# Setup of a fused attention and mixture-of-experts kernel laid out anew: context transposed a group ahead, value centrings moved, first pair's maxima spread by matmul

### What is the reference?

```python
q, k, v = layernorm(x), ctx, ctx                       # 8 heads of 32
gates   = concat([q, k, v]) @ [igate_w; fgate_w].T + bias
F       = cumsum(log_sigmoid(fg))                      # along the sequence
log_D   = where(tril, F[:, None] - F[None, :] + ig[None, :], -inf)
m       = max(log_D, axis=-1)
C       = (q @ k.T / sqrt(32)) * exp(log_D - m)
h       = (C / (max(abs(sum(C)), exp(-m)) + 1e-6)) @ v
x       = x + tanh(g0) * per_head_norm(h) * norm_w     # mean and variance of each head
z       = layernorm(x)
logits  = relu(z @ rw1 + rb1) @ rw2 + rb2              # router: two experts and their softmax
x       = x + tanh(g1) * sum of the two experts' relu(z @ ew1 + eb1) @ ew2 + eb2, weighted
```

### What does the change do?

The loads of the second group go ahead of the gate constants. Context chunks are transposed a group ahead of the x chunks, in a fixed order that the semaphore counts follow; the normalised x and its statistics are double-buffered. Three centrings stay in the setup, the fourth stands behind the last gates, and two stand at the end of each of bodies 0 and 1. The scan's input is summed in PSUM by two matmuls (input gates by the identity, log forget gates by a negative triangle) and no longer from a copied difference. For the first pair the maxima are spread by matmuls with identity columns, onto a large number written above the diagonal by another matmul, and the decay reads them from PSUM; the DRAM round trip serves pairs 1 to 7 alone. The product with `normg`, the floors (`nm`) and the split of the router's first weights move into bodies 0 and 1. An Exp of one column stands behind the Ln.

The diff, cut to its core:

```diff
...
+T_ORDER = ((0, 2), (0, 3), (1, 2), (1, 3), (0, 0), (0, 1), (2, 2), (2, 3), (3, 2), (3, 3), (1, 0), (1, 1),
+           (2, 0), (2, 1), (3, 0), (3, 1))
+def copied(g, c):
+    return T_ORDER.index((g, c)) + 1
...
             sp.dma_start(cst_sb[:], cst).then_inc(ident_in, 16)
             load_group(0)
-            for dst, src in ((w_gate, wg), (gate_b, gb.partition_broadcast(P)),
-                             (norm_sb, norm_w.partition_broadcast(P))):
+            load_group(1)
+            for dst, src in ((w_gate, wg), (gate_b, gb.partition_broadcast(P))):
                 sp.dma_start(dst[:], src).then_inc(cst_in, 16)
-            sp.dma_start(g2[:, 0:1], g_x.partition_broadcast(P)).then_inc(cst_in, 16)
-            sp.dma_start(g2[:, 1:2], g_f.partition_broadcast(P)).then_inc(cst_in, 16)
-            for g in range(1, NB // GB):
-                load_group(g)
+            load_group(2)
+            load_group(3)
+            sp.dma_start(tri[:], tri_in).then_inc(tri_in_s, 16)
+            sp.dma_start(norm_sb[:], norm_w.partition_broadcast(P)).then_inc(norm_in, 16)
+            sp.dma_start(g2[:, 0:1], g_x.partition_broadcast(P)).then_inc(norm_in, 16)
+            sp.dma_start(g2[:, 1:2], g_f.partition_broadcast(P)).then_inc(norm_in, 16)
...
-                load_m(0, u)
+                load_m(1, u)
             def body(j):
                 p = j - 2
-                if has(j + 1):
+                if j and has(j + 1):
...
+            def transposes_T(g, *chunks):
+                for c in chunks:
+                    if c < 2:
+                        pe.wait_ge(xn_ready, GB * (g + 1))
+                    else:
+                        pe.wait_ge(ctx_in_s[g], 32)
+                    if g:
+                        pe.wait_ge(qkT_ready, copied(g - 1, c))
+                    for u in range(GB):
+                        src = xn[:, g % 2, u, :] if c < 2 else pairs[:, 2 * g + u // 2, 2 + u % 2, :]
+                        ins = pe.transpose(ps[:, c, u * P:(u + 1) * P], src[:, c % 2 * P:(c % 2 + 1) * P], ident[:])
+                    ins.then_inc(t_done, 1)
...
             def center_v(p):
-                reached(pe, v_ready, p)
+                pe.wait_ge(qkT_ready, copied(p // 2, 3))
+                reached(pe, v_ready, p - 1 if p > 4 else p)
                 for u in range(2):
                     for c in range(2):
-                        ins = pe.matmul(VC[:, u, c * P:(c + 1) * P], qk_of(p, u, 2 + c), cmat[:],
+                        ins = pe.matmul(VC(p)[:, u, c * P:(c + 1) * P], qk_of(p, u, 2 + c), cmat[:],
                                         start=True, stop=True)
                 ins.then_inc(vc_done, 1)
...
+                if b == 0:
+                    pe.wait_ge(d_ready, 2)
+                if u == 0:
+                    pe.wait_ge(v_ready, p + 1)
...
+                if j < 2:
+                    center_v(4 + 2 * j)
+                    center_v(5 + 2 * j)
...
-            for g in range(NB // GB):
-                for c in (2, 3, 0, 1):
-                    transposes_T(g, c)
-                if g:
-                    gates_back(g - 1)
+            def first_maxima(u, part):
+                if part == 0:
+                    if u == 0:
+                        pe.wait_ge(tri_in_s, 16)
+                        pe.wait_ge(far_ready, 1)
+                        pe.wait_ge(gts_ready, 1)
+                    else:
+                        pe.wait_ge(v_ready, 4)
+                    for q in range(2):
+                        pe.matmul(M0[u][:, q, :].rearrange("p (h t) -> p h t", h=4), tri[:, 0, :],
+                                  far_i[:].unsqueeze(1).broadcast_to([P, 4, P]), start=True, stop=False)
                 else:
-                    pe.wait_ge(setup_dve, 1)
-                gates(g)
-                if g:
-                    center_v(2 * g - 2)
-                    center_v(2 * g - 1)
-            gates_back(NB // GB - 1).then_inc(gts_done, 1)
+                    pe.wait_ge(m_ready, 1)
+                    for h in range(NH):
+                        ins = pe.matmul(M0[u][:, h // 4, h % 4 * P:(h % 4 + 1) * P],
+                                        ident[:, NH * u + h:NH * u + h + 1].broadcast_to([P, P]), m_sb[:],
+                                        start=False, stop=(h % 4 == 3))
+                    ins.then_inc(m0_done, 1)
+            transposes_T(0, 2, 3)
+            transposes_T(1, 2, 3)
+            transposes_T(0, 0, 1)
+            center_v(0)
+            transposes_T(2, 2, 3)
+            pe.wait_ge(setup_dve, 1)
+            gates(0)
+            center_v(1)
+            transposes_T(3, 2, 3)
+            transposes_T(1, 0, 1)
+            gates(1)
+            gates_back(0)
+            transposes_T(2, 0, 1)
+            center_v(2)
+            gates(2)
+            transposes_T(3, 0, 1)
+            gates_back(1)
+            gates(3)
+            gates_back(2)
+            gates_back(3).then_inc(gts_done, 1)
+            scores(0, 0)
+            center_v(3)
+            pe.wait_ge(gts_ready, 1)
+            pe.matmul(AT, gts[:, 0, :, :].rearrange("p b h -> p (b h)"), ident[:], start=True, stop=False).then_inc(ig_done, 1)
+            first_maxima(0, 0)
             pe.wait_ge(lf_ready, 1)
-            pe.matmul(FC, triu_incl[:], lf[:].rearrange("p b h -> p (b h)"), start=True, stop=True).then_inc(f_done, 1)
-            pe.wait_ge(a_ready, 1)
-            pe.transpose(AT, a_sb[:].rearrange("p b h -> p (b h)"), ident[:]).then_inc(at_done, 1)
-            center_v(PAIRS - 2)
-            pe.wait_ge(m_ready, 1)
-            reached(pe, v_ready, PAIRS - 1)
+            pe.matmul(AT, lf[:].rearrange("p b h -> p (b h)"), triu_neg[:], start=False, stop=True).then_inc(at_done, 1)
+            pe.matmul(FC, triu_neg[:], lf[:].rearrange("p b h -> p (b h)"), start=True, stop=True).then_inc(f_done, 1)
+            first_maxima(1, 0)
+            first_maxima(0, 1)
+            first_maxima(1, 1)
+            pe.wait_ge(d_ready, 1)
             pe.transpose(MT, m_sb[:], ident[:]).then_inc(mt_done, 1)
-            pe.wait_ge(fm_ready, 1)
-            center_v(PAIRS - 1)
-            pe.wait_ge(v_ready, PAIRS)
             for j in range(BODIES):
...
                 ve.scalar_tensor_tensor(lf[:], f_raw, 0.0, lp[:], ALU.min, ALU.subtract).then_inc(lf_ready, 1)
+                ve.wait_ge(at_done, 1)
+                ve.tensor_tensor_scan(m_sb[:], zeros[:, 0:P], AT, -3.0e38, ALU.add, ALU.max).then_inc(m_ready, 1)
                 ve.wait_ge(f_done, 1)
-                link(ve.tensor_copy(fcum[:], FC))
-                ve.tensor_tensor(a_sb[:], gts[:, :, 0:8], fcum[:].rearrange("p (b h) -> p b h", b=NB),
-                                 ALU.subtract).then_inc(a_ready, 1)
-                ve.wait_ge(at_done, 1)
-                ve.tensor_tensor_scan(m_sb[:], zeros[:, 0:P], AT, -3.0e38, ALU.add, ALU.max).then_inc(m_ready, 1)
-                ve.wait_ge(mt_done, 1)
-                ve.tensor_tensor(fm[:].rearrange("p b h -> p (b h)"), fcum[:], MT, ALU.add).then_inc(fm_ready, 1)
-                ve.wait_ge(nm_ready, 1)
-                ve.tensor_scalar(nm[:], nm[:], EPS_DEN, DEN_MAX, ALU.add, ALU.min).then_inc(nme_ready, 1)
+                link(ve.tensor_copy(fneg[:], FC))
+                ve.tensor_tensor(a_sb[:], gts[:, 0, :, :], fneg[:].rearrange("p (b h) -> p b h", b=NB),
+                                 ALU.add).then_inc(a_ready, 1)
+            def floors(part):
+                if part == 0:
+                    ve.wait_ge(mt_done, 1)
+                    ve.tensor_tensor(fm[:].rearrange("p b h -> p (b h)"), MT, fneg[:], ALU.subtract).then_inc(fm_ready, 1)
+                else:
+                    ve.wait_ge(nm_ready, 1)
+                    ve.tensor_scalar(nm[:], nm[:], EPS_DEN, DEN_MAX, ALU.add, ALU.min).then_inc(nme_ready, 1)
...
+                if j == 0:
+                    floors(0)
+                    ve.wait_ge(tanh_ready, 1)
+                    link(ve.tensor_scalar(normg[:], norm_sb[:], tg[:, 0:1], None, ALU.mult))
+                if j == 1:
+                    ve.wait_ge(nme_ready, 1)
+                    rest_of_rw1()
...
             ve.wait_ge(setup_pool, 6)
+            group_var(0)
             norm_group(0)
             consts(ve)
             for c in range(2):
                 link(ve.tensor_copy(w_gc[:, c, 0:16], w_gate[:, c, :]))
-            ve.wait_ge(tanh_ready, 1)
-            link(ve.tensor_scalar(normg[:], norm_sb[:], tg[:, 0:1], None, ALU.mult))
             ve.tensor_tensor(w_gc[:, 2:4, 0:16], w_gate[:, 2:4, :], w_gate[:, 4:6, :], ALU.add).then_inc(setup_dve, 1)
-            for g in range(1, NB // GB):
-                norm_group(g)
+            group_var(1)
+            group_var(2)
+            norm_group(1)
+            group_var(3)
+            norm_group(2)
+            copy_gates(0)
+            norm_group(3)
+            copy_gates(1)
```

(126 more changed lines are left out.)

60 lines of the change are left out of this document (25 added, 35 removed).

### What does the profiler show before the change?

The page is one execution under the profiler, slowest core; times in us unless marked ns, Lnnn a source line. Parts: engine busy times, 40 slices in busy tenths (PEclk is TensorE's granted clock), DMA queues, the critical chain, the costliest instruction groups (busy, mean ns, idle before and its releaser), DMA issues.

```text
span 512.9 us, 12002 instructions
## 1 busy us (share of the span) xinstructions
PE 430.3 (84%) x3111; PEld 381.5 (74%) x3112; DVE 293.7 (57%) x671; ACT 251.7 (49%) x500; POOL 217.3 (42%) x261
## 2 busy tenths in 40 slices
PE   2885599997999770199997999989989999999970
PEld 2574589886999660077996899978979999999970
DVE  3622266886787757447557644575775554445540
ACT  1345565775576552054475344645743444444430
POOL 1100445366576644413534355434445445445321
PEclk9996556999898995589999999999989999999996
DMA  6902223467212625153524922234212222222210
GB/s 203 277 1 87 84 86 121 170 243 120 87 64 62 204 87 158 36 178 92 137 42 112 277 41 41 41 98 127 41 21 43 40 41 41 41 41 41 32 23 10
DMA packets 44654, 47.34 MB, mean 92 GB/s; under 512 B 16736, under 2 KB 38880, under 8 KB 44496
## 3 DMA queue, kind: packets, MB, share of 16 engines
q1 hardware_dynamic: 30864, 28.32, 18.8%
q0 software_dynamic: 8512, 10.26, 12.0%
q10 hardware_dynamic: 5248, 8.39, 4.9%
HBM read 37.29 MB, written 9.73 MB: 92 GB/s over the span
## 4 chain that ended last, share of the span: by engine, by line
PE 67%; DVE 9%; issue 7%; DMA 6%; ACT 4%; POOL 3%; ACTq 1%; SPq 1%; DVEq 0%; POOLq 0%
PE ps L724 22%; PE ps L704 18%; PE ps L601 9%; PE ps L713 6%; PE ps L583 3%; DMA meta_tab<-meta,slot_i 2%; DMA m_bc<-m_dram 2%; PE ps L693 1%; DMA pairs<-in_x_dram 1%; DVE w2l L843 1%; PE ps L562 1%; PE ps L612 1%; PE ps L572 1%; ACT d_sb L1101 1%; PE ps L593 1%
## 5 line engine op out<-in xcount | busy, mean ns | idle before, releaser
L415 POOL TENSOR_TENSOR spare<-half 128x1 f32<-128x1 f32 x102 | 39.1, 383 | 184.2 <-ACT pairs L1225 120.2
L724 PE MATMUL ps<-w2h,hTh 128*128 x312 | 92.6, 297 | 11.1 <-DVE hTl L1043 11.0
L724 PE MATMUL ps<-w2l,hTh 128*128 x312 | 89.3, 286 | 0.0
L724 PE MATMUL ps<-w2h,hTl 128*128 x312 | 89.2, 286 | 0.0
L1336 POOL DMA_INDIRECT out_dram<-pairs,meta_s x39 | 66.4, 1703 | 26.4 <-POOL spare L415 21.6
L724 PEld LDWEIGHTS ps<-w2h,hTh 128*128 128x128 f32 x312 | 60.5, 194 | 13.8 <-issue 13.6
L1225 ACT ACTIVATE pairs<-pairs,meta_s 128x256 f32<-128x256 f32 x39 | 19.9, 510 | 93.5 <-DVE pairs L1049 73.0
L724 PEld LDWEIGHTS ps<-w2l,hTh 128*128 128x128 f32 x312 | 60.7, 195 | 0.0
L724 PEld LDWEIGHTS ps<-w2h,hTl 128*128 128x128 f32 x312 | 60.6, 194 | 0.0
L1212 ACT ACTIVATE pairs<-ps 128x1024 f32<-128x1024 f32 x39 | 40.0, 1026 | 38.2 <-PE ps L704 21.1
L1034 DVE TENSOR_TENSOR pairs<-ps,b 128x512 f32<-128x512 f32 x78 | 50.2, 685 | 12.7 <-PE ps L713 12.7
(11 more groups left out here) (159 smaller groups left out, 843.1 us busy)
## 6 DMA issues: line engine op xcount, KB each, us to landing
m_bc<-m_dram SPq DMA_DIRECT2D x16, 512.0 KB, 4.0
pairs<-in_L_ffn_ew_dram SPq DMA_DIRECT2D x8, 1024.0 KB
pairs<-in_L_ffn_ew_dram ACTq DMA_DIRECT2D x8, 1024.0 KB
pairs<-in_ctx_dram SPq DMA_DIRECT2D x8, 256.0 KB, 6.4
pairs<-in_x_dram SPq DMA_DIRECT2D x8, 256.0 KB, 6.5
out_dram<-xr SPq DMA_DIRECT2D x8, 256.0 KB
xf_tab<-xf SPq DMA_DIRECT2D x8, 256.0 KB
hbuf<-in_L_ffn_rw_dram SPq DMA_DIRECT2D x1, 1024.0 KB
```

The costliest lines, as they stand in the source:

```text
L415: step.inc(pool.tensor_tensor(spare[:], half[:, 0:1], half[:, 0:1], ALU.add))
L724: ins = pe.matmul(YP, t[:, m, :], w[:, bass.ds(place_of(code), 1), m, :].rearrange("p a n -> p (a n)"), start=first, stop=last)
```

### How long did it take before?

| what | value |
|---|---|
| time before, median of 3 runs | 513.84 us (512.5 to 515.55) |
| profiled execution: its own time, and its span | 514.79 us, 512.9 us |
| TensorE (PE) busy | 430.3 us, 84% of the span |
| VectorE (DVE) busy | 293.7 us, 57% |
| ScalarE (ACT) busy | 251.7 us, 49% |
| GpSimd (POOL) busy | 217.3 us, 42% |
| granted TensorE clock, mean | 0.903 |

### What did the forecast say?

Before the attention bodies' steady pace, chains rather than one engine were taken as the bound. About 8, 5 and 1 us saved put the first decay 14 us earlier; less 4 us given back leaves 10: 503.5 us predicted, between 498.5 and 508.5.

### Did it help?

New time over old: 0.973, so faster.

The kernel takes 501.53 us (496.51 to 504.78, 4 runs) against 514.69 us (512.5 to 518.02, 4 runs) before. The ratio is 0.973 with a 95% interval of 0.9679 to 0.9781: faster, by 13.2 us as the difference of the medians. The profiled execution is the fastest of the four, 496.51 us with a span of 494.7 us, of which TensorE is busy 423.1 us (86%).

A forecast was written before the change was run, and what follows sets the result against it.

The forecast's parts named there:

- 14 us earlier: Start of the first decay: about 14 us earlier, from the shorter setup, the first pair's matmul spread and the maxima's direct building.
- Setup shorter by about 8 us: Setup: four of eight centrings leave, a fifth goes behind the gates, normalisation overlaps transposes; about 8 us in all.
- Maxima without the detour over a copied difference: 1 us: Before the first decay: building the maxima without the detour over the difference saves about 1 us.
- The first pair's maxima spread by matmul instead of by way of DRAM: 5 us: Before the first decay: 8.5 us by way of DRAM become sixteen matmuls, some 3 us to the first tile; about 5 us saved.
- Given back in bodies 0 and 1: Bodies 0 and 1: four centrings at half clock cost 3 us, the router weights' split in body 1 costs 1 us.
- Behind the second body nothing changes: After body 1: no further change, so the remaining 10 us gain should reach the end.
- The way to the other side: Setup loses full clock some 20 us earlier, ending at about 517 us; chances 0.04 within 0.5%, 0.03 slower by more.
- The forecast of 10 us less: Whole kernel: 14 us gained before the first decay less 4 us given back in the bodies, so 10 us.

### Why was the prediction right?

The main cause is that the first decay (the first work of the attention bodies that needs the maxima) starts earlier: at 38.1, 38.4 and 40.8 us in three traces of the changed kernel (the first and two repeats), at 53.5 us in the one trace before. The prediction put it 14 us earlier; it was 15.5, 15.1 and 12.7 us. Step by step:

- *Setup shorter by about 8 us, because three centrings with their copy waits leave it and the transposes of the context overlap the wait for x.* Right: the gate bias, behind which the gates are complete, starts 7.3 to 8.4 us earlier (30.7 to 31.8 us against 39.1). With all eight centrings put back into the setup it stood at 37.0 us. Counted from the first transposes of x, which come 0.6 to 1.1 us later in that execution, the three centrings are worth 4.6 to 5.3 us. The rest, about 3 us, goes with the new order of loads and transposes, which no run tests by itself; in the chains that ended last, TensorE's work begins behind the second group's x in the trace before (landed at 14.3 us) and behind the first group's in the first trace after (7.6 us).
- *Maxima without the detour over a copied difference: 1 us.* From the gate bias to the scan it took 5.1 us before and 3.7, 4.2 and 3.7 us after: 0.9 to 1.4 us.
- *The first pair's maxima spread by matmul instead of by way of DRAM: 5 us, with some 3 us estimated, from no row, to the first tile (the pair's first sequence).* From the scan to the first decay it took 9.3 us before and 3.6, 3.1 and 5.3 us after: 4.0 to 6.2 us. With this one part undone the kernel took 516.8 us against 509.1 us for the changed kernel on the same chip, and in two comparisons it was only 0.5% and 1.0% under the kernel before (ratios 0.9952 and 0.9904), where the changed kernel was 2.0 to 2.7% under it. 1.8 to 2.0 us of what the stretch lost is not the spread's: by way of DRAM it took 7.3 and 7.5 us in the new order, because the causal select took 1.1 us there and 3.1 us before, when VectorE was splitting the router weights beside it. The prediction counted the long select as the way's own.
- *Given back in bodies 0 and 1: 3 us for four centrings, priced at half clock, and 1 us for the split of the router weights.* The sum is too large: from the first decay to the first router transposes it took 25.0 us before and 26.6, 28.1 and 28.0 us after, so 1.6 to 3.1 us were given back. The prediction's price of about 2 us a pair fits where the clock was half (3.8 us for the two pairs of body 1). But the bodies ran at more than the half clock that it reckoned with: the mean granted clock of that stretch was 0.50 before and 0.83, 0.73 and 0.74 after, and in the first trace the two pairs of body 0 took 2.0 us together. What that clock gave back to the other work of the bodies was not measured by itself. With the centrings put back in the setup the stretch took 24.7 us, 1.8 to 3.4 us less. The split was sized by its own 1.9 and 2.3 us, though it shares its place with the centrings: moved ahead of body 1 it brought 0.9 us in the trace with the same mean clock (2.5 us against a repeat with a lower one), and the time did not fall (510.2 us against 509.1).
- *Behind the second body nothing changes.* Not contradicted: from the first router transposes to the end it took 434.4 us in the one trace before, and 430.1, 438.5 and 435.3 us in three traces of the changed kernel, whose repeats ran on two chips; with a scatter of 8 us a change of a few us could hide there. The 18.2 us between the two first spans (512.9 and 494.7 us) hold 4.3 us of that kind, which no repeat shows.
- *The way to the other side: the setup's thinner TensorE stream loses the full clock, and the run ends at about 517 us.* On the whole the opposite came: from the gates to the first decay the mean granted clock was 0.57 before and 1.00, 0.77 and 0.81 after. A loss came in part: in one repeat the clock was 0.50 from 32 to 34 us, which put the scan 0.5 us later, though not the first decay; in the other the spread's matmuls ran for 5.2 us instead of 3.7 at a granted clock of 0.70 between 38 and 42 us; and in both the first centrings in the bodies took 3.6 and 3.5 us instead of 2.0. From the gates to the first router transposes that makes 35.5 and 36.9 us instead of 33.9, so 1.6 and about 3 us, and not the 13.5 us between the forecast and the 517 us.

The forecast of 10 us less was thus a little short of the measured 13.2 us (11.3 and 13.0 us beside the repeats), and part of its closeness is luck: the part of the setup beyond the centrings and the 3 us to the first tile were set without rows, and the half clock in the bodies, counted as a cost, did not come in full.

The first router transposes came 13.9, 12.0 and 9.8 us earlier, which is the measured gain of the kernel within what its runs scatter. What stays open is how the clock and the shorter way share the spread's worth. By way of DRAM the transposes came at 73.2 and 73.7 us, 4.5 to 9.1 us behind the changed kernel, while the first decay was 2.1 to 5.1 us behind. Filler matmuls on TensorE during the detour brought the transposes only 0.2 to 0.8 us forward, but the clock fell before or in the first product of the first pair all the same, so they didn't make the case that was to be tried. In time, the kernel by way of DRAM with 46 fillers took 507.5 us beside 505.3 us for the changed kernel (ratios to before 0.9801 and 0.9786), a difference inside their scatter; in the two executions that were traced the times stand 4.1 us apart (509.9 and 505.9 us), as the first router transposes do (4.2 us).

The Trainium skill ("TensorE: Matmul & The Clock Gate", section "What's actually happening") says that the granted clock has two levels, and of the start of a kernel that the number of matmuls at the lower one differs from run to run. No run here looks at the start; the traces agree on the scatter further on: one and the same first centrings of the bodies took 2.03, 3.64 and 3.46 us in three executions.

### What carries over to other kernels?

Where one chain runs through the setup, sum its links to one event that all later work awaits (here the first decay), and look for that event in the trace after; the time then follows it, less what was moved behind it. A round trip through DRAM that only spreads a row over the partitions (1.5 and 3.9 us, and a select) can be replaced for the first consumer by matmuls with identity columns (2.7 to 4.9 us from the end of the scan to the first decay), and later consumers can keep the round trip. A new order can also change the clock that the work behind it meets: here the first bodies had 0.73 to 0.83 of it on average, where they had 0.50 before, so costs read at the old clock have to be checked against the new trace. Two pieces of moved work in the same body can hide one another, so taking one away shows the other and not its own price.

### What did the hardware show beyond that?

Work beside a GpSimd instruction can make it take nearly three times as long. Before the change the first causal select ran beside VectorE's split (2.31 us, two inputs in SBUF), and the kernel before has in its timeline:

```profile
...
50.29 3.13 POOL L1285 TENSOR_SCALAR_AFFINE_SELECT m_bc<-m_bc 128x1024 f32<-128x1024 f32 x1
...
```

The next select of the same size in the same trace took 1.08 us, and the first one took 1.10 us in the changed kernel and in both runs that kept the new order and sent the first pair's maxima by way of DRAM, where no split ran beside it. The Trainium skill ("SBUF — State Buffer", section "SBUF: two separate sides") says that VectorE with two SBUF inputs and a GpSimd operation that reads SBUF exclude each other on a shared port; this row agrees: the select starts 0.13 us after the split, takes 2.0 us longer than alone, and ends 0.95 us after the split's end at 52.47 us.

ScalarE's sixteen decays of the first pair took 4.25 us in the changed kernel, where they read the maxima from PSUM, and 4.78 us in the kernel before, where they read them from SBUF.

TensorE's clock also fell while it had work. In one execution of the changed kernel it was 1.00 to 31 us and 0.50 from 32 to 34 us, with TensorE busy in all of 26 to 34 us. With the first pair's maxima by way of DRAM and 46 filler matmuls meanwhile it was granted in full to 48 us, TensorE had waited 1.36 us up to 47.25 us, and from 49 to 54 us it was at half though busy throughout.

The wait for the first pair's slot writes (small scattered writes to DRAM that GpSimd issues) differs by run: VectorE wrote the next slots 6.9 us after the issue of the last of them in the first trace of the changed kernel, 8.4 and 9.1 us in its repeats, and 8.8 us before. That can be 1.5 to 2.2 us of what made the first execution 5 to 8 us shorter behind the first router transposes than its repeats (430.1 us against 435.3 and 438.5); the rest is open.
